# Another order of projections in a merged attention stage, and semaphores cleared one stage later

## The edit

The items are ordered anew: a block's tiles and values, in pairs, and its queries come one block ahead of their attention, and its keys up to two blocks ahead. The lead-in ends with the keys of block 1 instead of the tiles and queries of block 1. In the lead-in VectorE splits the tiles of block 0 and the context of block 1 before it works on the tiles of block 1, and it takes over GpSimd's splits of the query weights and of that context. Tiles of later blocks are prepared in slots 1 to 4 of a block instead of 0 to 3, the context is split in slots 4 and 5 instead of 4 to 7, and the queries are moved in slot 7 instead of 3. Of the 32 magnitude pieces VectorE sums 26 instead of 12, from slot 16 on, ScalarE 6 in slots 22 to 27. GpSimd clears the semaphores of the stage before ahead of each barrier, where it cleared those of the ending stage behind it.

```diff
-    ITEMS = [(kind, b, j) for kind, b in (("k", 0), ("v", 0), ("h", 0), ("q", 0), ("h", 1), ("q", 1)) for j in range(4)]
+    ITEMS = four("k", 0) + four("v", 0) + four("h", 0) + four("q", 0) + four("k", 1)
     FIRST = len(ITEMS)
     for n in range(1, NBLK):
-        ITEMS += [("k", n, j) for j in range(4)]
+        ITEMS += [(kind, n, j) for j in range(4) for kind in "hv"] + four("q", n)
         if n + 1 < NBLK:
-            ITEMS += [("v", n, 0), ("h", n + 1, 0), ("v", n, 1), ("h", n + 1, 1), ("h", n + 1, 2), ("h", n + 1, 3),
-                      ("v", n, 2), ("v", n, 3)]
-            ITEMS += [("q", n + 1, j) for j in range(4)]
-        else:
-            ITEMS += [("v", n, j) for j in range(4)]
+            ITEMS += four("k", n + 1)
...
-        for p in range(12, NP * NBLK):
-            PIECES += [(p, "act")] + ([(p, "dve")] if p >= 20 else [])
+        for p in range(16, NP * NBLK):
+            PIECES += [(p, "dve")] * (1 if p < 22 else 2) + [(p, "act")] * (22 <= p < 28)
...
             for j in range(TPB):
                 store("k", 0, j)
-            for k in range(KC):
-                load_ctx(1, k)
+                load_ctx(1, j)
+            load_k(0)
             for j in range(TPB):
                 store_x2(0, j)
-            load_k(0)
...
-            for k in range(KC):
-                w_low("q", k)
             for n in range(TPB, 2 * TPB):
                 power(n)
                 gather(n + 2)
-                if n == TPB + 1:
-                    for k in range(KC):
-                        c_low(1, k)
...
-                n = TPB * (b + 2) + w
-                tile = b + 2 < NBLK and w < TPB
+                n = TPB * (b + 2) + w - 1
+                tile = b + 2 < NBLK and 1 <= w < 1 + TPB
...
-            for j in range(TPB):
-                h_high_part(1, j)
             for j in range(4):
-                take("q", 1, j)
-                if j == 2:
+                take("k", 1, j)
+                if j == 1:
                     move_queries(0)
...
-                    if b + 1 < NBLK and w == 3:
+                    if b + 1 < NBLK and w == 7:
                         move_queries(b + 1)
...
             tile_stats(0)
+            w_low("q", 0)
             tile_stats(1)
+            w_low("q", 1)
             tile_normalise(0)
+            tile_stats(2)
+            w_low("q", 2)
+            tile_normalise(1)
...
             for j in range(TPB):
-                tile_stats(TPB + j)
                 h_low_part(0, j)
-                tile_normalise(TPB + j)
-            for j in range(TPB):
-                h_low_part(1, j)
+            for k in range(KC):
+                c_low(1, k)
+            tile_stats(TPB)
+            for n in range(TPB + 1, 2 * TPB):
+                tile_stats(n)
+                tile_normalise(n - 1)
+            tile_normalise(2 * TPB - 1)
...
         run(nc, new_sem, *args)
+        for s in used:
+            nc.gpsimd.sem_clear(s)
         nc.all_engine_barrier()
-        for s in own:
-            nc.gpsimd.sem_clear(s)
+        used[:] = own
```

More of the change, by code:

```diff
@@ L1494, in l1_attention, with four @@
     IN_QK = NQ * 16
-    ITEMS = [(kind, b, j) for kind, b in (("k", 0), ("v", 0), ("h", 0), ("q", 0), ("h", 1), ("q", 1)) for j in range(4)]
+    def four(kind, b):
+        return [(kind, b, j) for j in range(4)]
+    ITEMS = four("k", 0) + four("v", 0) + four("h", 0) + four("q", 0) + four("k", 1)
     FIRST = len(ITEMS)
     for n in range(1, NBLK):
-        ITEMS += [("k", n, j) for j in range(4)]
+        ITEMS += [(kind, n, j) for j in range(4) for kind in "hv"] + four("q", n)
         if n + 1 < NBLK:
-            ITEMS += [("v", n, 0), ("h", n + 1, 0), ("v", n, 1), ("h", n + 1, 1), ("h", n + 1, 2), ("h", n + 1, 3),
-                      ("v", n, 2), ("v", n, 3)]
-            ITEMS += [("q", n + 1, j) for j in range(4)]
-        else:
-            ITEMS += [("v", n, j) for j in range(4)]
+            ITEMS += four("k", n + 1)
     NI = len(ITEMS)
     AT = {item: i for i, item in enumerate(ITEMS)}
-    ROUND = {kb: n for n, kb in enumerate((k, b) for k, b, j in ITEMS if k != "h" and j == 0)}
+    ROUND = {item: sum(k != "h" and j == item[2] for k, b, j in ITEMS[:i]) for i, item in enumerate(ITEMS)}
     WHICH = {"k": 0, "v": 1, "q": 2}
@@ L1689, in landed @@
                 for j in range(4):
-                    sp.wait_ge(stored[j], 16 * (ROUND[kind, b] + 1))
+                    sp.wait_ge(stored[j], 16 * (ROUND[kind, b, j] + 1))
             def load_q(b):
@@ L1745, in _ @@
                 store_x2(1, j)
+            store("k", 1, 0)
+            store("k", 1, 1)
             for j in range(TPB):
                 load_x(2, j)
-            for j in range(2):
-                store("q", 1, j)
             for p in range(NP * NBLK):
@@ L1754, in _ @@
                     if w == 0:
+                        store("k", n, 2)
+                        store("k", n, 3)
+                    if 1 <= w < 5:
+                        store("v", n, w - 1)
+                    if w == 1:
+                        load_k(n)
+                    elif w == 5:
+                        load_v(n)
+                        store("q", n, 0)
+                        store("q", n, 1)
+                    elif w == 6:
                         store("q", n, 2)
                         store("q", n, 3)
-                    if w == 1:
                         load_q(n)
[L1759 to L1776, removed]
+                if b + 2 < NBLK:
+                    if w == 0:
+                        for k in range(KC):
+                            load_ctx(b + 2, k)
+                    if 2 <= w < 2 + TPB:
+                        store_x2(b + 2, w - 2)
+                    if w == 7:
+                        store("k", b + 2, 0)
+                        store("k", b + 2, 1)
+                if b + 3 < NBLK and w == 6:
+                    for j in range(TPB):
+                        load_x(b + 3, j)
                 if b and w == 3:
@@ L1790, in _ @@
                         sp.dma_start(y_next[:, j, :], x2[j * P:(j + 1) * P, :]).then_inc(next_in, 16)
[L1791 to L1799, removed]
-                    for j in range(TPB):
-                        load_x(n + 2, j)
                 if p == PIECES[0][0] - 2:
@@ L1877, in _ @@
                 normalise(2 * p + 1)
-                if b + 2 < NBLK and w >= NP - KC:
-                    c_low(b + 2, w - NP + KC)
+                if b + 2 < NBLK and w in (4, 5):
+                    c_low(b + 2, 2 * w - 8)
+                    c_low(b + 2, 2 * w - 7)
                 if tile and n + 2 < TPB * NBLK:
@@ L1898, in take @@
                 act.wait_ge(item_ready, i + 1)
-                if ROUND[kind, b]:
-                    act.wait_ge(stored[j], 16 * ROUND[kind, b])
+                if ROUND[kind, b, j]:
+                    act.wait_ge(stored[j], 16 * ROUND[kind, b, j])
                 half = "kq".index(kind)
@@ L1991, in _ @@
                     item_part(2 * p + 1)
-                    if b + 2 < NBLK and w >= NP - KC:
-                        c_high_part(b + 2, w - NP + KC)
-                    if b + 1 < NBLK and w == 3:
+                    if b + 2 < NBLK and w in (4, 5):
+                        c_high_part(b + 2, 2 * w - 8)
+                        c_high_part(b + 2, 2 * w - 7)
+                    if b + 1 < NBLK and w == 7:
                         move_queries(b + 1)
@@ L2148, in take_v @@
                 dve.wait_ge(item_ready, i + 1)
-                dve.wait_ge(stored[j], 16 * ROUND["v", b])
+                dve.wait_ge(stored[j], 16 * ROUND["v", b, j])
                 dve.tensor_tensor(outs[:, j, :], proj[:, i % 2, :], v_b[:], ALU.add).then_inc(v_taken, 1)
@@ L2193, in _ @@
             tile_stats(0)
+            w_low("q", 0)
             tile_stats(1)
+            w_low("q", 1)
             tile_normalise(0)
+            tile_stats(2)
+            w_low("q", 2)
+            tile_normalise(1)
             dve.wait_ge(const_in, 32)
             take_v(0, 0)
-            tile_stats(2)
-            tile_normalise(1)
             take_v(0, 1)
             tile_stats(3)
+            w_low("q", 3)
             tile_normalise(2)
+            tile_normalise(3)
             take_v(0, 2)
-            tile_normalise(3)
             take_v(0, 3)
             for j in range(TPB):
-                tile_stats(TPB + j)
                 h_low_part(0, j)
-                tile_normalise(TPB + j)
-            for j in range(TPB):
-                h_low_part(1, j)
+            for k in range(KC):
+                c_low(1, k)
[4 more added lines that the diff above has]
+            tile_normalise(2 * TPB - 1)
             for p in range(NP * NBLK):
                 b, w = p // NP, p % NP
-                n = TPB * (b + 2) + w
-                tile = b + 2 < NBLK and w < TPB
+                n = TPB * (b + 2) + w - 1
+                tile = b + 2 < NBLK and 1 <= w < 1 + TPB
                 mask_scores(2 * p)
@@ L2646, in part @@
```

(2 more changed lines are left out.)

## What the kernel has to compute

```python
x = x + jnp.tanh(g_xattn[1]) * _L1_xattn_ref(_layernorm(x, axis=-1), ctx_2048, ctx_2048, L1_xattn_Wq, ...)
...
Q = (q @ Wq.T + bq).reshape(bs, sl, H, HD)
K = (k @ Wk.T + bk).reshape(bs, sl, H, HD)
V = (v @ Wv.T + bv).reshape(bs, sl, H, HD)
score = jnp.einsum('bshd,bsgd->bshg', Q, K)
weight = jax.nn.softmax(score, axis=-1)
attn = jnp.einsum('bshg,bsgd->bshd', weight, V).reshape(bs, sl, nf)
...
scale = jnp.maximum(jnp.mean(jnp.abs(w)), EPS)    # of both weights of the last feed-forward
```

## The kernel as it stood

| | us |
|---|---|
| median of 3 runs | 2162.28 |
| the profiled execution | 2160.28 |
| its span | 2158.5 |
| TensorE matmul busy | 1953.0 (90%) |
| VectorE busy | 998.5 (46%) |
| ScalarE busy | 837.7 (39%) |
| GpSimd busy | 1099.1 (51%) |
| merged stage: lead-in, from its first matmul to its first scores | 1492.36 to 1579.99 |
| merged stage: last matmul starts its run | 1831.50 |
| last stage: first matmul | 1846.04 |

### One profiled run, no edit

One profiled execution on the slowest core, in us unless ns is written; L12 is line 12 of the kernel. 1 busy time (PEld: TensorE's weight loads), 2 busy tenths in 40 slices (PEclk: granted clock), 3 DMA queues, 4 the chain that ended last, 5 costly groups with the idle time before them and its releaser, 6 DMA issues. The chain is left out here.

```text
span 2158.5 us, 30291 instructions
## 1 busy us (share of the span) xinstructions
PE 1953.0 (90%) x10428; PEld 1641.9 (76%) x10428; DVE 998.5 (46%) x1561; ACT 837.7 (39%) x1594; POOL 1099.1 (51%) x821
## 2 busy tenths in 40 slices
PE   6999999999999999969999599997499986799998
PEld 5888788878887788757887499996377764578886
DVE  3547654765476547533331233334466444583111
ACT  3327333633363335421121122223167876344332
POOL 5765576548754775442116855533534322744332
PEclk9999999999999999969999899998699987899999
DMA  4231333033312331254215555423786564521000
GB/s 143 98 107 51 112 103 127 30 129 106 105 52 95 120 106 70 73 188 161 103 50 210 199 181 168 148 92 106 196 230 173 141 155 147 166 102 55 19 20 20
DMA packets 173917, 251.29 MB, mean 116 GB/s; under 512 B 45088, under 2 KB 69664, under 8 KB 173792
## 3 DMA queue, kind: packets, MB, share of 16 engines
q1 hardware_dynamic: 158704, 205.23, 30.0%
q0 software_dynamic: 9472, 34.09, 4.8%
q10 hardware_dynamic: 5616, 10.23, 1.2%
HBM read 182.92 MB, written 66.58 MB: 116 GB/s over the span
## 5 line engine op out<-in xcount | busy, mean ns | idle before, releaser
L238 POOL TENSOR_TENSOR a_w_hl<-a_w_raw,a_w_hl 128x2048 fp32r<-128x2048 f32 x65 | 299.8, 4613 | 162.0 <-ACT a_w_hl L300 161.9
L413 PE MATMUL a_proj<-a_c_hl,a_w_hl 128*128 128x512 f32 x768 | 184.4, 400 | 22.2 <-DVE a_w_hl L530 20.2
L300 ACT ACTIVATE a_w_hl<-a_w_raw 128x2048 fp32r<-128x2048 f32 x66 | 126.2, 1912 | 161.7 <-PE a_proj L413 106.7
L413 PEld LDWEIGHTS a_proj<-a_c_hl,a_w_hl 128*128 128x128 f32 x768 | 147.0, 193 | 54.9 <-issue 20.2
L487 PE MATMUL a_proj<-a_w_hl,a_a_hl 128*128 128x512 f32 x768 | 179.5, 392 | 3.9 <-DVE a_a_hl L586 3.9
L413 PE MATMUL a_proj<-a_w_hl,a_c_hl 128*128 128x512 f32 x768 | 181.3, 392 | 0.0
L319 ACT ACTIVATE a_sq<-a_proj,a_vecs 128x512 f32<-128x512 f32 x128 | 87.9, 689 | 232.8 <-PE a_proj L413 156.1
L413 PE MATMUL a_proj<-a_a_hl,a_w_hl 128*128 128x512 f32 x768 | 176.4, 390 | 0.0
L487 PEld LDWEIGHTS a_proj<-a_w_hl,a_a_hl 128*128 128x128 f32 x768 | 142.7, 188 | 34.3 <-POOL a_w_hl L238 5.5
L413 PEld LDWEIGHTS a_proj<-a_a_hl,a_w_hl 128*128 128x128 f32 x768 | 143.6, 188 | 29.7
L262 POOL TENSOR_TENSOR a_ssum<-a_ssum,a_sq 128x512 f32<-128x512 f32 x112 | 145.6, 1300 | 39.7 <-ACT a_sq L319 36.1
(11 more groups left out here) (251 smaller groups left out, 3663.2 us busy)
## 6 DMA issues: line engine op xcount, KB each, us to landing
a_w_raw<-in_a_ki_w SPq DMA_DIRECT2D x18, 1024.0 KB, 5.1
a_w_raw<-in_a_vi_w SPq DMA_DIRECT2D x16, 1024.0 KB, 5.1
a_w_raw<-in_a_q_w SPq DMA_DIRECT2D x16, 1024.0 KB, 5.1
a_w_raw<-in_a_o_w SPq DMA_DIRECT2D x16, 1024.0 KB, 5.4
b_gu_raw<-in_b_gate_up POOLq DMA_DIRECT2D x32, 352.0 KB, 3.7
l_sorted_rows<-b_zeros SPq DMA_DIRECT2D x39, 256.0 KB, 3.3
b_hs<-l_sorted_rows SPq DMA_DIRECT2D x39, 256.0 KB, 3.2
l_expert_out<-b_yg ACTq DMA_DIRECT2D x39, 256.0 KB, 3.4
```

Of the source, the lines that this page charges most:

```text
L238: pool.tensor_tensor(w_hl[:, s, 1], w_raw[:, s], f32(w_hl[:, s, 0]), ALU.subtract)\
L300: act.activation(w_hl[:, i % 2, 0], w_raw[:, i % 2], ACT.Copy).then_inc(w_high, 1)
L413: mm = pe.matmul(proj[:, j, :], left, right, start=(k == 0 and n == 0), stop=(k == KC - 1 and n == 2))
```

## Measured

The kernel needs nearly the same time, 0.34% less.

The changed kernel takes 2162.19 us (median of 20 runs, 2157.29 to 2168.55) against 2167.88 us for the kernel before in the same comparison (20 runs, 2158.06 to 2174.73). The ratio is 0.9966, with a 95% interval of 0.9955 to 0.9978: 0.3% faster, where 1.7% was forecast.

The account below looks back on a forecast made before the run. In the fill TensorE was the engine to be fed, held up by VectorE's order. From 2162 us, minus 30 (fill), 9 and 1 (clears), plus 4 (slots), gave 2126 us, range 2108 to 2147.

Parts of the forecast that it names:

- The fill: Merged stage before its slots: 33 us with TensorE unfed become about 8, block 1's transposes leave (about 5): 30 us gained.
- The slots: Merged stage's 32 slots: 22 instead of 20 hold items, VectorE work bunches, pieces share two buffers: 4 us net lost.
- The rival to the forecast: VectorE holds up 22 short slots by 2 us each, fill gains little: about 2172 us; no separate chance given.
- The clears: Stage starts: GpSimd's earlier semaphore clears hide under work, gaining 5 us (merged), 4 us (last), maybe 1 us (experts).

## Looking back

### Why the forecast of 36 us became 6

**Main cause.** The change shortens the fill of the merged stage (its first matmul to its first scores) by 25 us, and the 32 slots behind it give 21 us back. They took 253.4 us before and 274.8 after, because work that later steps need was put right in front of them: the context split ahead of the keys, the queries' move ahead of each block's first scores, and three weight pieces to a slot with two buffers. With these three places relieved (the first by leaving out part of two splits, so that it is less work too) and the semaphore clears put back, the slots took 248.8 us and the kernel 0.9859 of the time before, [0.9828, 0.989]; the change as made has 0.9966.

**The fill: right.** I expected that VectorE's order held the queries up: it waited 8.78 us for the next block's tile before it split transposes that were ready. Thirty us were forecast. From the first transpose to the queries' first matmul it was 31.1 us (1520.03 to 1551.15) and is now 5.2 (1520.72 to 1525.90); four transposes, 5 us, left the fill too. New waits of 5.28 and 3.37 us took part of it, and 25.2 us were left. That an engine waits at the first instruction in its program that isn't ready, and holds back what stands behind, is what the 8.78 us show. The Trainium skill, "PSUM — Partial Sum Buffer", section "Engine vs sequencer instructions", says the same: the queues of ScalarE, VectorE and GpSimd are strictly first in, first out. By that rule, the trace agrees: the wait went when the order went.

**The slots: the term that was mis-sized, 4 us forecast and 21.4 measured.** I had seen that the move of the queries came just ahead of each block's first scores and that three pieces would share two buffers, and took 4 us for them together; the context split ahead of the keys I hadn't priced at all. The places are:

- The last two of four context chunks are split in slot 5, and the keys that need them start slot 6. TensorE stood 3.69 and 3.44 us and then ran its next twelve matmuls in 5.46 and 5.21 us instead of 3.0. Those slots took 15.28 and 14.36 us. The keys had waited for this split before the change too, 1.43 and 2.39 us, with slots of 10.15 and 11.11 us; so the change added 8.4 us. (A second trace of the same merged stage, with only the clears changed, had 10.14 and 13.84 us, which leaves 5.7.) With the two splits cut to a sixteenth, the slots took 11.57 and 8.73 us and the kernel 0.9945 of the time before.
- The move of the queries, 1.9 us on ScalarE, ended slot 7. TensorE stood 2.04, 2.04 and 5.74 us ahead of the first scores, and the three slots took 10.9 us more than before the change. With the move put behind that slot's exponentials, the three seams lost 5.6 us, two slots behind them 3.2 us more, and the kernel took 0.9944.
- Three pieces in two buffers: engines waited 16.2 us for pieces' loads, where they had waited 12.1 before the change; 6.80 us of it held VectorE in one slot, which took 11.32 us instead of 8.72. Dealt out two to a slot, they waited 4.0 us, all slots took 263.0 us, and the kernel took 0.9954.

The three gains in the slots are 11.9, 11.8 and 11.7 us taken singly, 35 us in all, against 26.0 us together. But two executions of the same slots differed by 6 us (274.8 and 268.6 with only the clears changed). Against the 268.6 the gains are 5.7, 5.6 and 5.6 us, 17 in all, and 19.8 together, so a single trace gives each place's size no better than that. By time, none of the three edits alone is clear of the change as made: their intervals reach up to 0.9970, 0.9971 and 0.9981, and 0.9966 lies in each.

A fourth place is left. The 12 slots with a transpose and a value product each took 7.3 us on average; before the change the four slots with the same pair took 6.34 to 6.40 us. By an estimate from these numbers that is 11 us in all, of which 3.2 us stood behind the seams. TensorE's waits there are put down to GpSimd's normalised probabilities, 0.26 to 0.55 us at a time. No edit made these slots much shorter (86.6 us for the 12 with everything together, from 87.7), and why they are longer stays open.

The rival to the forecast was that VectorE, with statistics, split and value copy to do, holds up every short slot and waits for pieces, at 2 us in each of 22 slots. The statistics cost about 1 us a block: four slots took 29.3 and 29.7 us with them and 28.6 without. The waits for pieces did come, but mostly in the late slots. And the fill, which by the rival gained little, gained 25 us.

**The price of a wait is more than the wait.** I counted waits as idle time. In slot 6, the first with new keys, idle time rose to 3.69 us, and the twelve matmuls behind it took another 2.4 us longer, at a granted clock of 0.50; the granted clock of the stretch with the items was 0.93 against 0.98 before. The Trainium skill, "TensorE: Matmul & The Clock Gate", section "HAM oscillation — how this bites in real kernels", describes a kernel whose TensorE waits for its next slice and starts each time at the lower clock. By that rule, the trace agrees: with the wait gone, the same twelve matmuls took 3.00 us. But not every wait was charged so. Over all traces, behind eight waits of 2.85 to 3.75 us ahead of such keys the twelve matmuls took 4.57 to 5.46 us. Behind six waits of 1.2 to 2.4 us they took 3.0 us four times and 4.58 and 5.46 us twice, and nearly the same wait (2.39 and 2.37 us) of the same merged stage had either outcome in two executions. So the second part of the price ran from nothing to 2.5 us for twelve matmuls.

**The clears: wrong in sign.** I forecast 10 us of gain, since GpSimd would clear while others work. But the clears stand behind the join of all engines that ends a stage, and ahead of the barrier that starts the next. Before the change, GpSimd alone started late (1489.49 against 1483.79 for ScalarE in the merged stage). After it, all engines start late and together (1486.0). The merged stage's first matmul waits 10.1 us instead of 12.1 and the experts' comes 1.8 us earlier. At the last stage ScalarE starts 13.1 us after the last matmul instead of 7.5, and TensorE's wait grows from 12.7 to 13.7 us. VectorE and GpSimd, which had started one after the other there, now start together: four splits of VectorE take 1.66 us on average instead of 0.69, the first 36 matmuls 12.15 us instead of 10.39, and the stage up to VectorE's last addition 307.6 us instead of 305.0. At the end two rounds of clears follow each other, and the span ends 10.0 us after that addition instead of 6.0. With the new clears alone the kernel took 1.0019 of the time before, [1.0003, 1.0035], which is 4 us slower (2.6 us between the medians), and its splits took 1.66 us too; with the clears put back in the changed kernel they took 0.69.

**The account.** The traces put 17 us of the miss on the slots (21.4 against 4), 15 us on the clears (10 forecast as gain, 4.6 lost in the four stretches outside fill and slots) and 5 us on the fill (25.2 against 30). That is 37 us, the whole way from 36 us of gain to 0.9 of loss. The two profiled executions are equal within 1 us; the medians of 20 runs differ by 5.7 us, since the profiled execution of the kernel before was 8 us under its median.

### What to carry to other kernels

When a gain is forecast in a pipeline's fill, go through every moved piece of work behind it and ask who needs it next and how long before that it now ends; a producer put into the slot just ahead of its consumer costs the consumer its slack in every round. Price a wait of TensorE as a range: the idle time alone, or the idle time and matmuls at the lower clock behind it. Work put ahead of a barrier is hidden only if it also stands ahead of the join that comes before the barrier; read from the trace when each engine arrives. And look at what starts together after such a move: two engines that had taken turns may slow each other.

### What the runs showed of the hardware

Clearing semaphores one by one is not free: in the changed kernel 64 records of clears ahead of the last barrier kept four engines from 2152.0 to 2156.2 us, and the last stage's own, 44 records behind it, ran from there to the span's end at 2159.4. Such a record lasts 38 ns in the median.

VectorE's splits of 128x512 numbers at the last stage's start took 0.69 us each while GpSimd computed nothing, and 1.66 us on average beside GpSimd's splits. All five traces with the new clears show the second, all three with the old ones the first.

A wait of TensorE could cost the slot behind it. With the queries' move at the end of slot 7, TensorE stood 2.04 us, the granted clock was 0.68 from 1627 to 1631, and the first value product of the next slot took 4.23 us for twelve matmuls against 3.00 us one slot later; in block 2 it took 3.58 us. With the move out of the way these slots fell from 7.9 to 6.3 us. In one other execution the slot took 6.32 us in spite of the same stand, at a granted clock of 1.00, so the stand doesn't always lower the clock. What decides it was not isolated.
